# Four steps of an attention epilogue moved from VectorE to GpSimd

## The diff under test

The first, second and fourth step of `add_up` (scaling the low sum, adding it, the product with the inverse) and `output` (the residual) are issued by GpSimd instead of VectorE. GpSimd works them off in order behind semaphores. The inverse stays on VectorE as `invert`, after chunk 12; `elu` moves from after chunk 20 to after chunk 22. `take` and the masks are unchanged.

```diff
--- before.py
+++ after.py
@@ -1235,6 +1235,34 @@
                 nc.gpsimd.memset(ones, 1.0).then_inc(ones_ready, 1)
                 nc.gpsimd.memset(mean[:, :, D:C1], TINY).then_inc(mean_done, 1)
 
+                def add_up(s, n):
+                    g, a = s // NP, s % NP
+                    heads = slice(2 * a, 2 * a + 2)
+                    pool.wait_ge(summed, PARTS * s + 2 * TAKEN + n)
+                    if n == 0:
+                        ins = nc.gpsimd.tensor_tensor(low[:], low[:], blocks_of(ratio, g)[:, :, heads].unsqueeze(3).to_broadcast(
+                            [P, GB, 2, C1]), ALU.mult)
+                    elif n == 1:
+                        ins = nc.gpsimd.tensor_tensor(bsum[:], bsum[:], low[:], ALU.add)
+                    else:
+                        if a == 0 and g > 0:
+                            pool.wait_ge(o_out, 16 * g)
+                        ins = nc.gpsimd.tensor_tensor(
+                            o[:, :, 2 * a * D:2 * (a + 1) * D].rearrange("p b (k d) -> p b k d", k=2), bsum[:, :, :, 0:D],
+                            inv[:].unsqueeze(3).to_broadcast([P, GB, 2, D]), ALU.mult)
+                    ins.then_inc(summed, 1)
+
+                def output(g):
+                    pool.wait_ge(elu_ready, g + 1)
+                    nc.gpsimd.tensor_tensor(o, o, blocks_of(xs, g), ALU.add).then_inc(o_ready, 1)
+
+                pool.wait_ge(exp_out, 3)
+                for s in range(NSW):
+                    for n in (0, 1, 3):
+                        add_up(s, n)
+                    if s % NP == NP - 1:
+                        output(s // NP)
+
             @block.vector
             def _(vec):
                 count = [0]
@@ -1341,33 +1369,13 @@
                     vec.wait_ge(summed, before + 4)
                     nc.vector.tensor_tensor(bsum[:, r], bsum[:, r], sums_ps[:, r, :, 0:C1], ALU.add).then_inc(summed, 1)
 
-                def add_up(s, n):
-
-                    g, a = s // NP, s % NP
-                    heads = slice(2 * a, 2 * a + 2)
-                    vec.wait_ge(summed, PARTS * s + 2 * TAKEN + n)
-                    if n == 0:
-                        ins = nc.vector.tensor_tensor(low[:], low[:], blocks_of(ratio, g)[:, :, heads].unsqueeze(3).to_broadcast(
-                            [P, GB, 2, C1]), ALU.mult)
-                    elif n == 1:
-                        ins = nc.vector.tensor_tensor(bsum[:], bsum[:], low[:], ALU.add)
-                    elif n == 2:
-                        ins = nc.vector.reciprocal(inv[:], bsum[:, :, :, D])
-                    else:
-                        if a == 0 and g > 0:
-                            vec.wait_ge(o_out, 16 * g)
-                        ins = nc.vector.tensor_tensor(
-                            o[:, :, 2 * a * D:2 * (a + 1) * D].rearrange("p b (k d) -> p b k d", k=2), bsum[:, :, :, 0:D],
-                            inv[:].unsqueeze(3).to_broadcast([P, GB, 2, D]), ALU.mult)
-                    ins.then_inc(summed, 1)
+                def invert(s):
+                    vec.wait_ge(summed, PARTS * s + 2 * TAKEN + 2)
+                    nc.vector.reciprocal(inv[:], bsum[:, :, :, D]).then_inc(summed, 1)
 
                 def elu(g):
                     vec.wait_ge(neg_exp, g + 1)
                     nc.vector.scalar_tensor_tensor(o, neg, -1.0, o, ALU.add, ALU.max).then_inc(elu_ready, 1)
-
-                def output(g):
-                    vec.wait_ge(elu_ready, g + 1)
-                    nc.vector.tensor_tensor(o, o, blocks_of(xs, g), ALU.add).then_inc(o_ready, 1)
 
                 vec.wait_ge(low_d_done, NQ)
                 vec.wait_ge(s_out, 16)
@@ -1385,19 +1393,15 @@
                             if c == 1:
                                 take(s - 1, 0)
                                 take(s - 1, 1)
-                            if 6 <= c < 14 and c % 2 == 0:
-                                add_up(s - 1, (c - 6) // 2)
-                            if c == 20 and s % NP == 0:
+                            if c == 12:
+                                invert(s - 1)
+                            if c == 22 and s % NP == 0:
                                 elu(s // NP - 1)
-                            if c == 23 and s % NP == 0:
-                                output(s // NP - 1)
 
                 take(NSW - 1, 0)
                 take(NSW - 1, 1)
-                for n in range(4):
-                    add_up(NSW - 1, n)
+                invert(NSW - 1)
                 elu(NIG - 1)
-                output(NIG - 1)
 
 
 def general_attention(nc, sem, sb, banks, v):
```

## The program it belongs to

```python
def _L1_gnn_ref(h, adj, W, a):
    Wh = (h @ W).reshape(N, H, D)
    s_src = jnp.einsum('nhd,hd->nh', Wh, a_src)
    s_dst = jnp.einsum('nhd,hd->nh', Wh, a_dst)
    e = s_src[:, None, :] + s_dst[None, :, :]
    e = jnp.where(e >= 0, e, ALPHA * e)
    e = jnp.where(adj[:, :, None] > 0, e, NEG_INF)
    attention = jax.nn.softmax(e, axis=1)
    h_prime = jnp.einsum('ijh,jhd->ihd', attention, Wh)
    return jax.nn.elu(h_prime.reshape(N, H * D))

h = jnp.maximum(_layernorm(x, axis=-1), 0.0)
x = x + _L0_gnn_ref(h, adj)
h = jnp.maximum(_layernorm(x, axis=-1), 0.0)
x = x + _L1_gnn_ref(h, adj, L1_gnn_W, L1_gnn_a)
```

## Baseline

| what | value |
|---|---|
| median of 3 runs | 1214.99 us (1214.31 to 1217.72) |
| the profiled execution: time, span | 1212.85 us, 1211.3 us |
| busy: TensorE, VectorE, ScalarE, GpSimd | 92%, 92%, 71%, 4% |
| from 900 to 1000 us: TensorE, VectorE, ScalarE, GpSimd busy | 97.93, 98.77, 96.91, 0.00 us |
| granted TensorE clock from 900 to 1000 us | 1.00 of full speed |
| first `take` (L1334) of the first and of the last sweep | 815.9 and 1193.23 us |
| spacing of one block's three matmuls from the next block's, at the end of the last sweep | 0.205 us |
| end of VectorE's work: residual (L1370) starts | 1202.99 us, for 1.22 us |
| mean of line 726 (VectorE, float16) over the whole kernel | 700 ns |

### One profiled run, no edit

How to read it: one execution, slowest core, us unless ns; L and a number is a source line. 1 busy time by engine, 2 the same in 40 slices (tenths; PEclk the granted TensorE clock), 3 DMA queues, 4 the chain that set the end, 5 groups by cost and what they waited for, 6 DMA issues and landing times. The chain is left out here.

```text
span 1211.3 us, 25050 instructions
## 1 busy us (share of the span) xinstructions
PE 1117.7 (92%) x9291; PEld 726.1 (60%) x9291; DVE 1113.2 (92%) x1524; ACT 860.8 (71%) x1124; POOL 53.0 (4%) x51
## 2 busy tenths in 40 slices
PE   2899999999999999999999863999999999999994
PEld 0344444443444444344444451999999999999894
DVE  5899999998999998899999859999999999999995
ACT  3766666564666565466664256999999999999992
POOL 1960000000000000000000000000000000000000
PEclk9999999999999999999999997999999999999997
DMA  7754545353455454344530007112501430241000
GB/s 243 245 174 152 177 140 174 126 191 123 133 182 175 140 164 151 105 160 155 162 118 36 2 2 314 37 36 98 196 24 54 173 143 19 106 173 74 19 2 19
DMA packets 39182, 148.91 MB, mean 123 GB/s; under 512 B 8824, under 2 KB 13560, under 8 KB 32892
## 3 DMA queue, kind: packets, MB, share of 16 engines
q1 hardware_dynamic: 39040, 147.02, 35.4%
HBM read 111.22 MB, written 35.72 MB: 121 GB/s over the span
## 5 line engine op out<-in xcount | busy, mean ns | idle before, releaser
L1110 PE MATMUL psum<-vals,work 128*128 128x165 f16 x4096 | 420.9, 236 | 9.9 <-DVE bsum L1342 6.8
L745 DVE TENSOR_TENSOR acc<-psum,acc 128x1024 f32<-128x1024 f32 x256 | 312.9, 1222 | 23.6 <-PE psum L412 13.4
L1110 PEld LDWEIGHTS psum<-vals,work 128*128 128x128 f16 x4096 | 314.1, 97 | 15.8 <-issue 8.8
L412 PE MATMUL psum<-pick,hparts 128*128 128x512 f16 x1024 | 267.4, 384 | 0.1
L443 PE MATMUL psum<-rest_pick,hparts 128*128 128x512 f16 x1024 | 251.3, 379 | 4.4 <-DVE acc L754 4.4
L285 ACT CAST code<-psum 128x512 f16<-128x512 f32 x256 | 150.0, 586 | 147.3 <-PE psum L397 147.1
L293 ACT CAST rest_code<-psum 128x512 f16<-128x512 f32 x256 | 151.4, 592 | 125.7 <-PE psum L431 125.6
L1113 PE MATMUL psum<-work,mask 128*128 128x132 f16 x1024 | 209.1, 220 | 0.0
L1113 PE MATMUL psum<-acc,mask 128*128 128x132 f16 x1024 | 208.7, 219 | 0.0
L412 PEld LDWEIGHTS psum<-pick,hparts 128*128 128x128 f16 x1024 | 100.7, 99 | 124.4 <-issue 9.4
L443 PEld LDWEIGHTS psum<-rest_pick,hparts 128*128 128x128 f16 x1024 | 99.6, 98 | 120.1 <-issue 5.8
(11 more groups left out here) (147 smaller groups left out, 988.7 us busy)
## 6 DMA issues: line engine op xcount, KB each, us to landing
wh<-in_adj_t SPq DMA_DIRECT2D x128, 512.0 KB, 3.8
mask_t_dram<-mask_t SPq DMA_DIRECT2D x32, 1024.0 KB, 6.7
mask<-mask_t_dram SPq DMA_DIRECT2D x16, 2048.0 KB, 8.4
srow<-s_dram SPq DMA_DIRECT2D x4, 1024.0 KB, 5.4
wh<-s_dram SPq DMA_DIRECT2D x4, 1024.0 KB, 10.6
out_x<-acc SPq DMA_DIRECT2D x4, 512.0 KB, 3.2
last_row<-rest_code SPq DMA_DIRECT2D x64, 1.0 KB, 2.4
xs<-in_x SPq DMA_DIRECT2D x1, 256.0 KB, 3.0
```

The lines of the kernel that those rows point to most:

```text
L412: last = nc.tensor.matmul(near_ps[s % 2][:, side * GW:(side + 1) * GW], hparts[:, WIN * window(u) + q, k, :], pick[half][r][:, q % 2, side ...
L745: nc.vector.tensor_tensor(acc_of(u), near_ps[s % 2], acc_of(u), ALU.max).then_inc(maxed, 1)
L1110: nc.tensor.matmul(banks[b][:, k * CH:(k + 1) * CH], m[:, k, b * P:(b + 1) * P], vals[:, c, 2 * a + k, :], start=(c == 0 and k == 0), stop ...
```

## Expected

The prediction took TensorE, VectorE and ScalarE as nearly level in the attention. It summed -4 us regained in the sweeps and +3 us at the end to -1 us: 1214 us, range 1208 to 1219.

## Timing with the edit

New time over old: 1.0096, so slower.

The changed kernel takes 1225.87 us (median of four runs, 1224.49 to 1229.81) against 1214.65 us (four runs of the kernel before): ratio 1.0096, 95% interval 1.0080 to 1.0112. It is slower by about 1%, where 1214 us with a range of 1208 to 1219 had been predicted.

What follows compares the result with a forecast made beforehand.

Steps and rivals of the forecast that it cites:

- What bounds the sweeps: In the attention, TensorE, VectorE and ScalarE are nearly level; feeding TensorE sooner gains at most 1.4 us per sweep.
- The gain of 0.6 us per sweep: In attention sweeps, VectorE loses 2.1 us of work, 1.2 more every second one; 0.6 us regained each, 4 in all.
- The rival: In the attention, GpSimd slows VectorE's float16 work, giving back about 1.3 us per sweep: 1218 us; no separate chance stated.
- The tail: At the end nothing hides the moved steps: about 6.2 us on GpSimd against 3.3 on VectorE; with handovers, 3 us cost.

## Afterwards

### Why the prediction was wrong

**The main cause.** 1214 us were predicted and 1225.87 us measured (ratio 1.0096). The changed kernel is slower because GpSimd's four instructions, which read SBUF, and VectorE's masks (the matrices that it hands on to TensorE), which it makes from two SBUF operands, hold each other up: beside them the masks are longer by 0.89, 1.12, 0.79 and 2.17 us, and the four instructions take 2.05, 1.64, 1.90 and 3.33 us where they take 1.08, 1.29, 1.05 and 2.34 alone. That it is the reading, and not the arithmetic, was not shown. The seven stretches between the first take of one of the eight sweeps and that of the next (the take is where VectorE empties the sums out of PSUM) add up to 377.37 us in the kernel before and 391.23 us in the changed one. With the same order and handovers but GpSimd instructions of 2 to 4 elements they took 374.31 us; with memsets of about the same length as the real instructions, which read nothing, 374.32 us. So the real instructions cost 16.9 us there, and it is the stall that costs, not that GpSimd is busy. Put beside the untouched kernel before, the same four instructions cost its sweeps 24.4 us.

A single instruction shows the difference: a mask of 0.68 us took 2.85 us beside the residual and 0.68 us beside a memset.

**What bounds the sweeps: right in the main.** It was said that TensorE, VectorE and ScalarE are nearly level and that little can be gained. With the moved work taken off VectorE and almost none on GpSimd, seven sweeps fall from 377.37 to 374.31 us, by 3.1 us; the estimate was 4 us. That the two are close is in part luck: the gain was counted as 0.6 us in every sweep, but the four sweeps in which no group is finished gained nothing (53.2 us in both), and the three with a group's elu and residual about 1.0 us each (54.73 to 55.08 us became 53.83).

**The gain of 0.6 us per sweep: this step failed.** It counted VectorE's freed 2.1 us per sweep (and 1.2 us more in every second) as if GpSimd's work were free to VectorE. In the changed kernel the masks carry 0.89 + 1.12 + 0.79 = 2.8 us of stall per sweep, and 2.17 us more where the residual falls, so VectorE is busy for longer than before. The sweeps grow by 1.7 us, and by 2.2 to 2.5 us where the residual falls, instead of shrinking.

**The rival was named, but mis-sized.** The prediction took GpSimd's effect from a float16 line in the first stage, 892 ns on average beside GpSimd against 700, as a slowing by a quarter over some 4 to 6 us, 1.3 us a sweep, and let it cost at most the hoped-for gain (1218 us). It is no slowing by a share. An average of stalled and undisturbed instructions hid that a single one is held for nearly as long as GpSimd's instruction runs: 1.08, 1.29, 1.05 and 2.34 us alone, of which the masks bear 0.89, 1.12, 0.79 and 2.17. The trace of the kernel before shows this already: the ten instructions of that line beside GpSimd took from 679 to 1640 ns, half of them 722 or less, and away from GpSimd, from 100 to 600 us, none took more than 689.

**Where the stall falls: argued, not shown.** The first two GpSimd instructions start when the take ends. VectorE has then made no mask for 3.7 us, and ScalarE has to wait for one from 874.94 us on. The chain of waits of the changed kernel goes there through the stalled masks (VectorE's lines 1343, 1346 and 1340) and then through ScalarE's steps (line 1174):

```profile
874.83 1.12 DVE work L1343
875.95 1.56 DVE work L1346
877.51 2.26 DVE work L1340
879.80 2.19 ACT wh L1174 x2
881.99 4.16 ACT work L1174 x4
```

ScalarE stands idle for 2.61 us and, after one step, for 1.10 us more, until 879.80 us; from there it is the chain for a while. VectorE's own load rises by only 2.8 - 2.1 = 0.7 us in a sweep that finishes no group, and the sweep by 1.7 us, so load alone does not account for it. But no run moved the stall alone, and it is not cheap elsewhere: beside the untouched kernel before the same instructions start 15.8 us after the take and still cost such a sweep 2.7 us (55.87 against 53.2), with VectorE keeping its own steps.

**The tail: right.** 3 us were forecast for the end: 6.2 us of GpSimd for 3.3 us of VectorE, and handovers. From the last take to the end it is 20.81 instead of 18.07 us, 2.74 us more; GpSimd takes 1.08, 1.29, 1.05 and 2.34 us (5.8 in all) where VectorE took 0.70, 0.70, 0.68 and 1.22 (3.3). The forecast's rate, 1.235 us for a product of 512 elements, was again an average, of instructions from 1.04 to 1.57 us beside VectorE; alone such a product takes 1.05 us. By these lengths GpSimd takes 1.5 to 1.9 times as long as VectorE for the same step.

**What was not foreseen: 3.9 us back at the start.** The kernel before begins with GpSimd idle for 10.85 us ahead of its first selection; the changed one with 0.29 us. One added GpSimd addition of 4 elements behind the all-reduce, in the kernel before, removed that idle time, brought the first take from 815.86 to 811.99 us and gave a ratio of 0.9974 (0.9962 to 0.9985). So the sum is +13.9 in the sweeps, +2.7 at the end and -3.9 at the start, 12.7 us; 11.7 us were measured by the ratio (9.7 to 13.6).

### What to carry to other kernels

Before elementwise work goes from a full VectorE to GpSimd, look at what VectorE runs at that moment: where both read pairs of operands from SBUF, VectorE paid 75 to 93% of GpSimd's whole time here, and GpSimd took 1.5 to 1.9 times as long for the same work. Price it by the shortest and the longest of the single instructions, not by a group's mean, and ask what the stall meets: here even free work on GpSimd would have gained only 3.1 us in the sweeps. A better place may be beside VectorE instructions that read PSUM, which kept their length in the first stage (1209 to 1226 ns beside GpSimd, 1201 to 1227 without it), but no run moved the work there; at the very end of this kernel, with VectorE idle, it was simply slower (5.8 us for the four steps instead of 3.3).

### What the runs showed of the hardware

In the kernel with the small addition GpSimd stood idle for 10.10 us between the memsets behind the all-reduce and the addition, where nothing depends on it. Both kernels whose last GpSimd work is the all-reduce and memsets (the one before and the one with memsets) had 10.8 us of idle time ahead of line 611 at the start of an execution; all five with an ordinary addition or product behind the all-reduce had 0.29 us there. The traces have two MODIFY_POOL_CONFIG instructions, of 11 or 12 ns each, in GpSimd's queue ahead of line 611 and two ahead of the all-reduce in all seven kernels, and two more behind the all-reduce, ahead of the ordinary instruction, in those five alone. What they do, the traces do not show; that the wait at the start depends on what GpSimd did last in the execution before is inferred from the seven kernels, not shown.

VectorE instructions of line 745, with one operand in PSUM, were not lengthened beside GpSimd: in the first stage of the kernel before, 22 of them (maxima of 1024 elements) took 1209 to 1226 ns from 30 to 80 us, while GpSimd was busy for 47 of the 50 us, and 1201 to 1227 ns from 100 to 600 us, while it stood still. (The takes, whose copies and additions last 0.42 us each in both kernels, say nothing of this, since no GpSimd instruction ran beside them.) Two SBUF operands are not the only case: line 726 of the first stage, which compares one float16 operand in SBUF with a constant, took up to 1640 ns in that window and at most 689 ns in the later one. GpSimd is held up as well: a product of 4 elements took 1.17 us on average beside VectorE's masks and 0.20 us at the end, alone.
